# Rounded queries and keys of causal attention moved to their rows by DMAs within SBUF

## The edit

The `Sel` products and ScalarE's copies of their results are gone. The DMA queue of SyncE copies from `hi` and `lo` to `QS` and `KS` instead: 24 copies for each unit and block, each of 16 rows of 512 values (32 KB), all of the same 512 columns. The quarter is multiplied into the query weights once. `QS` and `KS` are filled once with 0 and 1 by GpSimd and lie elsewhere in SBUF. `hi` and `lo` are two tiles each, used in turn by the blocks, and are written again when the copies of two blocks before have landed. The number of steps of prep in the weave falls accordingly, and the writes of the output are issued between the copies.

```diff
@@ -2222,9 +2222,7 @@
             xn = sb("xn3", [128, 2, T])
             WoP = sb("aWo", [128, 4, 256])
             WQK = sb("aWqk", [128, 2, 4, 128])
-            Sel = sb("Sel", [128, 8, 128], F32R)
             Wvn = sb("aWv", [128, 2, 256])
-            kone = sb("kone", [128, 1])
             negb = sb("negb", [128, 2, 128], BF16)
             eyeb = sb("eyeb", [128, 2, 128], BF16)
             selS = sb("selS", [128, 4, 32])
@@ -2237,18 +2235,18 @@
             ki = sb2("ki", [128, 2, 256], I32)
             kf = sb2("kf", [128, 2, 2, 256])
             ph2.close()
-            QS = [sb(f"QS{i}", [128, 2, SEQ], F32R) for i in range(2)]
-            KS = [sb(f"KS{i}", [128, 2, SEQ], F32R) for i in range(2)]
             Va = sb("Va", [128, 16, 288])
-            hi, lo = ([sb(f"{n_}{i}", [128, BW], F32R) for i in range(2)] for n_ in ("hi", "lo"))
             osb, On, inv = (sb(n_, [128, BW]) for n_ in ("osb", "On", "inv"))
             pm = sb("pm", [128, 4, 16, 4])
             mz = [sb(f"mz{i}", [128, 16, 128], BF16) for i in range(2)]
+            hi, lo = ([sb(f"{n_}{i}", [128, BW], F32R) for i in range(2)] for n_ in ("hi", "lo"))
+            QS, KS = ([sb(f"{n_}{i}", [128, 2, SEQ], F32R) for i in range(2)] for n_ in ("QS", "KS"))
             ph.close()
             TR = [Pb[0][:, i, :].rearrange("p (k m) -> p k m", k=2) for i in range(2)]
             tmp = [Pb[1 + i // 2][:, i % 2, :] for i in range(6)]
             NQ, NJ = 4, 8
 
+            PL = [load(f"place{i}") for i in range(2)]
             W3A, W3O, W3T = load("w3a"), load("w3o"), load("w3t")
             LN, WT, PH, PP, MN = stage("ln3"), stage("weights"), stage("phase"), stage("prep"), stage("attn")
             psn, psx, po = banks(PS[0:3]), banks(PS[0:7]), banks([PS[7]])
@@ -2263,9 +2261,33 @@
                     sp.dma_start(WoP[32 * j:32 * j + 16, :, :], d["aWo"][:, j, :, :]).then_inc(*W3O.tick(j))
                 for i, n_ in enumerate(("theta", "theta_noise", "phi", "phi_noise")):
                     sp.dma_start(th4[i][:, :, :], d[n_]).then_inc(*W3T.tick(n_))
-                for n in range(NB):
+
+                def result(n):
                     sp.wait_ge(*XT.has("attn", 4 * (n // 4) + 3, n % 4, 1))
                     sp.dma_start(both(out, n), both(xT, n)).then_inc(*OUT.tick(n))
+
+                def place(j, n):
+
+                    bs = slice(n * BW, (n + 1) * BW)
+                    sp.wait_ge(*WT.pool.has("KS1"))
+                    sp.wait_ge(*MN.pe.has("s2", j - 2, 3, 4 * n + 3, 1, 1))
+                    sp.wait_ge(*PP.dve.has("qk", j, n))
+                    for col, to, places in ((1, KS, ((hi, 0), (hi, 16), (lo, 48))), (0, QS, ((hi, 0), (lo, 16), (hi, 48)))):
+                        for pr in range(2):
+                            for hh in range(2):
+                                r = 64 * col + 32 * pr + 16 * hh
+                                for from_, o_ in places:
+                                    o_ += 64 * hh
+                                    sp.dma_start(to[j % 2][o_:o_ + 16, pr, bs].bitcast(F32), from_[n % 2][r:r + 16, :].bitcast(F32)).then_inc(
+                                        *PL[n % 2].tick(j, n, col, pr, o_))
+
+                for j in range(NJ):
+                    for n in range(NQ):
+                        place(j, n)
+                        if j == 5:
+                            result(n)
+                for n in range(4, NB):
+                    result(n)
                 sp.wait_ge(*OUT.total())
 
             def nothing(chunks):
@@ -2279,7 +2301,7 @@
                 for j in range(NJ):
                     for n in range(NQ):
                         if j + 1 < NJ:
-                            weave((main(j, n), 1.0), (prep(j + 1, n), (12 * n + 13) / (8 * n + 13 + 2 * (n == 0))))
+                            weave((main(j, n), 1.0), (prep(j + 1, n), (12 * n + 13) / (8 * n + 11)))
                         else:
                             for _ in main(j, n):
                                 pass
@@ -2289,8 +2311,14 @@
 
             def beside(n, step):
 
-                half = 4 * n + 4
-                return {1: "qk", 2: "max1", half: "place0", half + 1: "place1", half + 3: "max0"}.get(step)
+                return {1: "qk", 2: "max1", 4 * n + 7: "max0"}.get(step)
+
+            def placed(j, n):
+                return PL[n % 2].has(j, n, 0, 1, 112)
+
+            def placed_before(j, n):
+
+                return placed(j, n - 2) if n > 1 else placed(j - 1, n + 2)
 
             def following(j, n):
                 return (j, n + 1) if n + 1 < NQ else (j + 1, 0)
@@ -2337,20 +2365,13 @@
 
 
 
+
             def pe_qk(pe, j, n):
                 bs = slice(j // 4 * SEQ + n * BW, j // 4 * SEQ + (n + 1) * BW)
                 p = psx.fill("qk", j, n)
+                pe.wait_ge(*WT.dve.has("quarter"))
                 pe.wait_all(psx.freed("qk", j, n))
                 chain(pe, p[:, :], [(WQK[:, k, j % 4, :], xn[:, k, bs]) for k in range(2)]).then_inc(*PP.pe.tick("qk", j, n))
-
-            def pe_place(pe, j, n, col):
-                pe.wait_ge(*WT.dve.has("Sel"))
-                pe.wait_ge(*PP.dve.has("qk", j, n))
-                for pr in range(2):
-                    p = psx.fill("place", j, col, n, pr)
-                    pe.wait_all(psx.freed("place", j, col, n, pr))
-                    chain(pe, p[:, :], [(Sel[:, 4 * col + 2 * pr + i, :], (hi, lo)[i][n % 2][:, :]) for i in range(2)]).then_inc(
-                        *PP.pe.tick("place", j, col, n, pr))
 
             def pe_max(pe, j, n, pr):
                 p = psx.fill("max", j, pr, n)
@@ -2363,18 +2384,14 @@
 
             def pe_prep(pe, j, n):
                 Q, K = QS[j % 2], KS[j % 2]
-                if n == 0:
-                    for col in range(2):
-                        pe_place(pe, j, 0, col)
-                        yield
                 step = 0
                 for pr in range(2):
                     for qt in range(4 * n, 4 * n + 4):
                         qs = slice(qt * 128, (qt + 1) * 128)
                         for c in range(n + 1):
                             w = min(512, (qt + 1) * 128 - c * 512)
-                            pe.wait_ge(*PP.act.has("place", j, 0, n, 1))
-                            pe.wait_ge(*PP.act.has("place", j, 1, c, 1))
+                            pe.wait_ge(*placed(j, n))
+                            pe.wait_ge(*placed(j, n - 1))
                             p = [psx.fill("s", j, pr, qt, c, hh) for hh in range(2)]
                             for hh in range(2):
                                 rs = slice(64 * hh, 64 * hh + 64)
@@ -2397,10 +2414,6 @@
                                 pe_qk(pe, *following(j, n))
                             if also == "max1" and preceding(j, n)[0] >= 0:
                                 pe_max(pe, *preceding(j, n), 1)
-                            if also == "place0" and n + 1 < NQ:
-                                pe_place(pe, j, n + 1, 0)
-                            if also == "place1" and n + 1 < NQ:
-                                pe_place(pe, j, n + 1, 1)
                             if also == "max0":
                                 pe_max(pe, j, n, 0)
                             if also:
@@ -2498,19 +2511,9 @@
                         dve.tensor_copy(eyeb[rs, i, 64 * i:64 * i + 64], ident[rs, rs])
                         v = dve.tensor_scalar(eyeb[rs, i, 64 - 64 * i:128 - 64 * i], ident[rs, rs], 0.0, None, ALU.mult)
                 v.then_inc(*WT.dve.tick("eye"))
-                dve.tensor_tensor(kone[:, :], ident[:, 32:33], ident[:, 96:97], ALU.add)
                 dve.tensor_copy(selS[:, :, :], ident[:, :].rearrange("p (j c) -> p j c", j=4)[:, :, 16:17].broadcast_to([128, 4, 32]))
-                dve.tensor_scalar(Sel[:, :, :], ident[:, None, :].broadcast_to([128, 8, 128]), 0.0, None, ALU.mult).then_inc(
-                    *WT.dve.tick("Sel0"))
-                dve.wait_ge(*WT.dve.has("Sel0"))
-                for col, scale, places in ((0, 0.25, ((0, 48), (16,))), (1, 1.0, ((0, 16), (48,)))):
-                    for pr in range(2):
-                        r0 = 64 * col + 32 * pr
-                        for i in range(2):
-                            for o_ in places[i]:
-                                v = dve.tensor_scalar(Sel[:, 4 * col + 2 * pr + i, :].rearrange("p (h c) -> p h c", h=2)[:, :, o_:o_ + 16],
-                                                      ident[:, r0:r0 + 32].rearrange("p (h c) -> p h c", h=2), scale, None, ALU.mult)
-                v.then_inc(*WT.dve.tick("Sel"))
+                dve.wait_ge(*W3A.total())
+                dve.tensor_scalar(WQK[:, :, :, 0:64], WQK[:, :, :, 0:64], 0.25, None, ALU.mult).then_inc(*WT.dve.tick("quarter"))
 
             def dve_weights(dve):
 
@@ -2575,7 +2578,7 @@
                     yield
 
             def dve_qk(dve, j, n):
```

(28 more changed lines are left out.)

## The program it belongs to

```python
    import numpy as np
    num_heads = 16
    B, S, d_in = x.shape
    d_k = q_proj_weight.shape[0]
    head_size = d_k // num_heads

    def split_heads(t):
        return t.reshape(B, S, num_heads, head_size).transpose(0, 2, 1, 3)
    q = split_heads(jnp.einsum('bsd,kd->bsk', x, q_proj_weight))
    k = split_heads(jnp.einsum('bsd,kd->bsk', x, k_proj_weight))
    v = split_heads(jnp.einsum('bsd,kd->bsk', x, v_proj_weight))
    scale = jnp.float32(head_size) ** (-0.5)
    scores = jnp.einsum('bhtc,bhkc->bhtk', q, k) * scale
    causal = jnp.tril(jnp.ones((S, S), dtype=bool))
    scores = jnp.where(causal, scores, -jnp.inf)
    attn = jax.nn.softmax(scores, axis=-1)
    out = jnp.einsum('bhtk,bhkc->bhtc', attn, v)
    out = out.transpose(0, 2, 1, 3).reshape(B, S, d_k)
    return jnp.einsum('bsv,dv->bsd', out, o_proj_weight)

```

## Baseline

| what | value |
|---|---|
| median of 3 runs | 4119.66 us (4113.87 to 4124.5) |
| the profiled execution's own time | 4127.09 us |
| span of the profiled execution | 4125.3 us |
| PE (TensorE) busy over the span | 3707.0 us (90%) |
| DVE (VectorE) busy | 2558.0 us (62%) |
| ACT (ScalarE) busy | 1742.6 us (42%) |
| POOL (GpSimd) busy | 1088.5 us (26%) |
| mean granted TensorE clock | 0.946 of full speed |
| share of PE in the chain that ended last | 64% |
| layer of this change | about 2880 us to the end |

### Profiler output for the unedited kernel

The page is one execution under the profiler, slowest core; times in us unless marked ns, Lnnn a source line. Parts: engine busy times, 40 slices in busy tenths (PEclk is TensorE's granted clock), DMA queues, the critical chain, the costliest instruction groups (busy, mean ns, idle before and its releaser), DMA issues.

```text
span 4125.3 us, 48898 instructions
## 1 busy us (share of the span) xinstructions
PE 3707.0 (90%) x17844; PEld 2107.7 (51%) x17844; DVE 2558.0 (62%) x6020; ACT 1742.6 (42%) x3213; POOL 1088.5 (26%) x1141
## 2 busy tenths in 40 slices
PE   8899999787988898889769999998999999999997
PEld 6477777345444444454335555655644444444432
DVE  3534333646888877797754444433587787777781
ACT  2344333232344334333422333322226766666667
POOL 0611111602555545454512222222110010011001
PEclk7999999888999899999879999999889999999999
DMA  4355654214666656565610000000000000000000
GB/s 152 135 178 202 210 197 155 81 42 121 184 193 187 210 154 183 175 203 171 194 53 3 0 1 0 1 0 13 8 1 1 1 1 1 16 6 1 1 1 21
DMA packets 96161, 356.71 MB, mean 86 GB/s; under 512 B 15440, under 2 KB 42720, under 8 KB 85936
## 3 DMA queue, kind: packets, MB, share of 16 engines
q0 software_dynamic: 57328, 301.90, 23.6%
q1 hardware_dynamic: 37504, 49.58, 3.6%
q10 hardware_dynamic: 1088, 2.10, 0.2%
HBM read 322.32 MB, written 31.20 MB: 86 GB/s over the span
## 4 chain that ended last, share of the span: by engine, by line
PE 64%; DVE 21%; ACT 6%; issue 4%; POOL 3%; DMA 2%; POOLq 0%; SPq 0%; ACTq 0%; DVEq 0%
PE ps L171 49%; PE ps L2425 6%; DVE pm L2609 4%; PE ps L1947 2%; PE ps L1429 2%; DVE gathB L1606 2%; DVE hacc L1590 2%; DVE mi L1548 2%; POOL xs_sorted L1147 1%; ACT P L2756 1%; DVE tm L1506 1%; DVE fa L1856 1%; PE ps L2000 1%; DMA gathA<-in_tab,idx 1%; DVE mx L1544 1%
## 5 line engine op out<-in xcount | busy, mean ns | idle before, releaser
L2609 DVE TENSOR_REDUCE pm<-ps 128x1 f32<-128x512 f32 (+3 forms) x1280 | 693.7, 601 | 148.1 <-PE ps L171 142.9
L2756 ACT ACTIVATE P<-ps 128x512 f32<-128x512 f32 (+3 forms) x1280 | 588.9, 548 | 214.7 <-PE ps L171 213.1
L1745 POOL DMA_INDIRECT gathB<-in_tab,idx x256 | 280.1, 1094 | 458.3 <-PE ps L1429 389.1
L2804 POOL TENSOR_SCALAR_AFFINE_SELECT P<-P 128x256 f32<-128x256 f32 x256 | 103.5, 408 | 918.4 <-ACT P L2756 913.9
L1745 POOL DMA_INDIRECT gathA<-in_tab,idx x256 | 274.2, 1071 | 225.2 <-DVE gte L1562 147.5
L171 PE MATMUL ps<-KS,QS 64*128 64x512 f32 (+3 forms) x1280 | 301.7, 423 | 17.2 <-DVE pm L2609 3.8
L2425 PE MATMUL ps<-P,Va 128*32 128x512 f32 (+3 forms) x2560 | 300.0, 541 | 11.4 <-POOL P L2804 6.0
L171 PE MATMUL ps<-QS,KS 64*128 64x512 f32 (+3 forms) x1280 | 284.7, 421 | 7.4 <-DVE xT L2562 4.4
L171 PE MATMUL ps<-f,K 128*128 128x512 f32 x1024 | 254.7, 401 | 13.9 <-POOL f L2205 11.4
L171 PEld LDWEIGHTS ps<-KS,QS 64*128 64x128 f32 x1280 | 138.6, 184 | 240.0 <-DVE pm L2609 86.0
L171 PE MATMUL ps<-WS,xn 128*128 128x512 f32 x512 | 238.4, 607 | 0.0
(11 more groups left out here) (369 smaller groups left out, 7153.4 us busy)
## 6 DMA issues: line engine op xcount, KB each, us to landing
xs_sorted<-zero SPq DMA_DIRECT2D x1, 9088.0 KB, 33.1
xs<-xs_sorted SPq DMA_DIRECT2D x71, 128.0 KB, 2.3
ys_sorted<-ys SPq DMA_DIRECT2D x71, 128.0 KB, 1.7
gathA<-in_tab,idx POOLq DMA_INDIRECT x256, 6.0
gathB<-in_tab,idx POOLq DMA_INDIRECT x256, 5.3
out<-xT SPq DMA_DIRECT2D x8, 512.0 KB, 3.1
xT<-in_x SPq DMA_DIRECT2D x4, 512.0 KB, 9.1
xT<-in_x ACTq DMA_DIRECT2D x4, 512.0 KB, 8.6
```

What stands on the lines that cost most here:

```text
L1745: pool.indirect_dma_start(out=(GA, GB)[half][:, h, :], out_offset=None, in_=d[f"tab{half}"], in_offset=bass.IndirectOffsetOnAxis(ap=idx[t ...
L2609: dve.tensor_reduce(pm[:, 2 * pr + hh, qt, c:c + 1], psx.tile("s", j, pr, qt, c, hh)[:, 0:w], AX.X, ALU.max).then_inc(*psx.emptied(PP.dve, ...
L2756: act.activation(P_[:, hh, off:BW], psx.tile("s2", j, n, kt, pr, hh)[:, off:BW], ACT.Exp).then_inc(*psx.emptied(MN.act, "s2", j, n, kt, pr ...
L2804: pool.affine_select(out=P_, in_=P_, compare_op=ALU.is_ge, fill=0.0, base=0, pattern=[[0, 2], [1, 128]], channel_multiplier=-1).then_inc(* ...
```

## Forecast, written ahead of the run

The prediction took TensorE to set the pace: 4120 - 63 (removed products) + 4 (waits for VectorE) + 28 (waits for copies) = 4089 us. It named 4086 us, 4045 to 4140 in 8 of 10 cases.

## On the chip

The edit cost 1.0% of the run time.

The changed kernel takes 4165.27 us (median of 8 runs, 4154.92 to 4172.25) against 4120.71 us before; the ratio is 1.0104, 95% interval 1.009 to 1.0118. It is slower by about 45 us.

The account below looks back on a forecast made before the run.

Parts of the forecast that it names:

- the strongest way to the other side: Copies of 16 rows leave the queue every 0.87 us, 13 us lost eight times, about 4165 us; slower by over 0.3%: 0.19.
- That TensorE sets the pace, and that the removed products are worth 63 us: In attention TensorE is busy 868 of 900 us; removing 32 sets of eight products at 1.98 us saves 63 us.
- gave back 4 us for the whole layer: A slightly emptier TensorE waits for VectorE a little more often, adding 4 us.
- That a wait for the copies comes up at block 1, in seven units and once beside the phase layer: Copies for block 1, made at the start of block 0, come late, so TensorE stands still eight times, 28 us.
- That the wait is 3.5 us: At block 1, copies need 13 to 14 us where about 10 are there, so TensorE waits about 3.5 us each time.
- The issue was put at 0.43 us: From four issues in 1.71 us at the layer's start, 24 copies were put at about 10.3 us to issue.
- That the work behind the wait costs what it cost before: Behind the block 1 waits, the prediction had no term for slower work.
- That filling `QS` and `KS` once is free: For the fills of the query and key tiles, the prediction had no term.
- the forecast's sum of 4089 us: Whole kernel: 4120 less 63 for products, plus 4 for waits on VectorE, plus 28 for waits on copies.

## Afterwards

### Why the prediction was wrong

Forecast were 4086 us (4045 to 4140) and a gain; measured are 4165 us and a loss of 45. The prediction also named 4165 us, as the strongest way to the other side, if a copy left the queue only every 0.87 us. The kind of reason was right, copies that leave too slowly, but the equal number is luck: a copy left every 0.64 us (the pitch), the waits were 6.8 to 11.2 us and not 13, and the slower clock, the fills at the start of the layer and the waits for VectorE made up the difference.

**The main cause.** TensorE waits eight times, 63.9 us in all, each time for 24 small copies that the DMA queue issues one after another at 0.64 us each. With 12 copies of the same total bytes the kernel took 4092.9 us; with 24 copies of half the bytes 4164.4 us, no change. So it is the count of copies, not what they carry. Behind each wait TensorE's granted clock is low (0.50 to 0.70 over the next 6 us), which costs about 2.7 us more in each of seven units, 19 us, and up to 6 us beside the phase layer.

**That TensorE sets the pace, and that the removed products are worth 63 us: right in kind, too much given as net.** The eight `Sel` products of a unit and block, one set, cost 1.98 us, and the kernel has 32 sets. In the kernel with 12 copies, the stretch from the `hi` of unit 1, block 1, to the last `hi` fell from 840.6 to 803.5 us, by 37.1. In the kernel before that stretch holds 26 sets (208 products), which are 51.5 us. Most of the other 14.4 us went to waits. The rows show TensorE's waits between 3100 and 4000 us, in the kernel before, then in the one with 12 copies:

```profile
PE ps L171 <- DVE pm L2609: 6.9, 32, 0.3
```

```profile
PE ps L171 <- DVE pm L2608: 18.6, 82, 0.4
```

TensorE now waits for VectorE's maxima 82 times instead of 32, 12 us more, where the prediction gave back 4 us for the whole layer. (Over exactly the stretch from `hi` to `hi` it is 17.1 us against 6.4, and 1.6 us of waiting for copies come on top; about 2 us stay open.) The phase stretch, from the fill of `pm` to the `hi` of unit 1, block 1, gained only 2.2 us from its five sets (9.9 us), with one wait of 3.3 us for copies in it; 4.4 us stay open there, with a mean granted clock of 0.90 against 0.92.

**That a wait for the copies comes up at block 1, in seven units and once beside the phase layer: right.** Exactly these eight are in the trace.

**That the wait is 3.5 us: wrong, the step that turned the sign.** Two terms of it were mis-sized. The issue was put at 0.43 us, read from four loads out of HBM at the start of the layer; copies within SBUF of 16 rows left the queue every 0.64 us, so 24 of them with landing took 16.7 us and not 13 to 14. And TensorE had 7.7 us of other work, not 10. One part of that is the first step of block 1, which lies behind the wait: it was put at some 3 us, and in the kernel with 12 copies it took 4.7 us from TensorE's first product (3115.20) to the next `lo` (3119.89). So the first wait in attention was 9.0 us, and the others 6.8 to 7.9 us, 11.2 us beside the phase layer: 63.9 us for 28.

**That the work behind the wait costs what it cost before: not said, and wrong.** In the first wait in attention the granted clock went from 1.00 to 0.50 and was still there in the 6 us of work behind it. With TensorE kept busy through the wait the clock stayed at 1.00, and the work around the wait took 2.7 us less per unit. The Trainium skill, "TensorE: Matmul & The Clock Gate", section "What's actually happening", says that the clock has these two levels and that an idle array falls to the lower one; the trace agrees, with 0.50 granted from 3128 us on.

**That filling `QS` and `KS` once is free: not said, and wrong.** GpSimd's four fills of 3.5 to 3.7 us stretched VectorE's casts from 0.2 to 0.3 us to about 3.6 us, and the normalisation took 68.8 us instead of 60.2. With the fills put after the casts it took 62.0 us. The Trainium skill, "SBUF — State Buffer", section "Who interferes with whom", says that casts of VectorE and operations of GpSimd can want the same pair of ports, which goes to one of them for its whole instruction. The trace agrees: each slow cast ends less than 0.2 us after a fill does. Which of the two came first it does not settle for the first pair, whose starts lie 0.02 us apart. Why 1.8 of the 8.6 us stay with the fills moved was not looked into; in that kernel VectorE's new scaling of the query weights waits 2.6 us for a load.

**The sum of the longer layer** (53.7 us in the profiles, one of each kernel):

- 8.6 us are at its start, 6.8 of which went away with the fills put later.
- 11.5 us are in the phase stretch: a wait of 11.2, up to 6 for the clock, and five removed sets, 9.9 less. That leaves about 4 us open, as in the kernel with 12 copies.
- 32.3 us are in the woven units, from the `hi` of unit 1, block 1, to the last `hi`: seven waits, 52.6; the slow clock, 7 x 2.7 = 19; the waits for VectorE's maxima, 10.6 (17.0 us against 6.4); and the removed products, 26 x 1.98 = 51.5 less. That leaves about 2 us open.
- 1.3 us are behind the last `hi`, where TensorE's mean granted clock was 0.94 against 0.97.

Held against the forecast's sum of 4089 us, the waits for copies are 36 us above it, the slow clock some 25, the start 9 and the waits for VectorE's maxima some 8. That is about 78 us, where 76 were missed; with several us open above, so near an agreement is partly chance.

### What to carry to other kernels

Moving rows by DMA trades work of a compute engine for a chain of issues on a queue, and the chain is as long as the number of copies, whatever they carry: multiply the count of copies by the pitch, add the landing and hold it against the shortest stretch between making the data and using it, not against the mean. Take the pitch from copies of the same kind. A wait of the engine that sets the pace costs more than its length when its clock falls in it, so a forecast needs a term for the work behind.

### What the runs showed of the hardware

- Copies within SBUF left SyncE's queue every 0.63 to 0.64 us with 16 KB, 32 KB and 64 KB each, where loads of 16 rows from HBM left it about every 0.43 us. Landing took 1.8 us with 16 KB and 2.0 us with 32 and with 64 KB.
- In a wait of 9.0 us TensorE's granted clock fell to 0.50 and was 0.50 over the 6 us of work behind it. In the kernel with 12 copies it stayed at 1.00 behind a wait of 1.25 us, and had a mean of 0.72 over the 6 us behind the wait of 3.3 us beside the phase layer.
- Fills by GpSimd of 3.5 to 3.7 us held up casts to bf16 that take 0.2 to 0.3 us alone. Each ended 0.03 to 0.15 us after a fill did.
- TensorE's 40 products of 512 bf16 columns took 8.81 us, 0.22 us each, and hardly slowed the copies beside them: TensorE went on 17.0 us after the end of `lo` (3113.2 to 3130.2), against 16.7 us without them.
